# Inverse transform by halves of the rows, and an output that is added to in memory

**Trace summary.** How to read it: one execution, slowest core, us unless ns; L and a number is a source line. 1 busy time by engine, 2 the same in 40 slices (tenths; PEclk the granted TensorE clock), 3 DMA queues, 4 the chain that set the end, 5 groups by cost and what they waited for, 6 DMA issues and landing times.

```text
span 783.3 us, 15678 instructions; the slowest of 8 cores (778.2 to 783.3 us)
## 1 busy us (share of the span) xinstructions
PE 719.9 (92%) x4383; PEld 570.4 (73%) x4383; DVE 606.2 (77%) x921; ACT 447.8 (57%) x1032; POOL 340.0 (43%) x299
## 2 busy tenths in 40 slices
PE   1599999999789999997899989999999999999976
PEld 1589888898679999896799878888874545444433
DVE  5989999995177788776466499998743999999972
ACT  1466766676347666665355556665546656665533
POOL 4011010110025555555154477765551766777672
PEclk9899999999889999999999999999999999999988
DMA  7993333332535555551000111122210332322332
GB/s 187 231 265 96 101 94 93 107 96 69 148 121 162 175 176 176 164 175 43 28 1 15 41 41 43 41 68 68 82 41 13 94 96 80 108 82 92 98 99 76
DMA packets 56259, 78.05 MB, mean 100 GB/s; under 512 B 5096, under 2 KB 23280, under 8 KB 56176
## 3 DMA queue, kind: packets, MB, share of 16 engines
q1 hardware_dynamic: 51072, 68.11, 28.4%
q0 software_dynamic: 5104, 8.93, 4.8%
HBM read 51.86 MB, written 25.17 MB: 98 GB/s over the span
## 4 chain that ended last, share of the span: by engine, by line
PE 86%; DVE 6%; issue 5%; ACT 2%; DMA 1%; DVEq 0%; POOL 0%; ACTq 0%; SPq 0%; POOLq 0%
PE bank L784 7%; PE bank L640 4%; PE bank L698 4%; PE bank L868 4%; PE bank L793 4%; PE bank L675 4%; PE bank L794 4%; PE bank L662 4%; PE bank L861 4%; PE bank L669 4%; PE bank L642 4%; PE bank L751 3%; PE bank L773 3%; PE bank L816 3%; PE bank L765 3%
## 5 line engine op out<-in xcount | busy, mean ns | idle before, releaser
L1367 DVE SCALAR_TENSOR_TENSOR ring<-plane_a,taps,ring 128x1024 f32<-128x1024 f32 x112 | 179.4, 1606 | 15.0 <-ACT ring L1024 10.0
L1145 DVE SCALAR_TENSOR_TENSOR ring<-plane_a,taps,ring 128x1024 f32<-128x1024 f32 x105 | 132.7, 1276 | 6.6 <-PE bank L642 4.3
L1518 POOL TENSOR_TENSOR ring<-ring 128x512 f32<-128x512 f32 x31 | 62.7, 2022 | 67.4 <-DVE ring L1417 67.4
L1477 POOL TENSOR_TENSOR ring_r<-ring,ring_r 128x512 fp32r<-128x512 f32 x31 | 39.9, 1287 | 114.6 <-ACT ring_r L954 114.6
L1456 POOL DMA_DIRECT2D ring_r<-in_patches x32 | 16.9, 535 | 150.7 <-PE bank L642 150.7
L1507 POOL TENSOR_TENSOR ring<-ring 128x260 f32<-128x260 f32 x32 | 39.7, 1240 | 94.2 <-DVE ring L1348 94.2
L784 PE MATMUL bank<-ring,squares 128*128 128x260 f32 x256 | 61.6, 384 | 3.1 <-DVE ring L1348 3.1
L784 PEld LDWEIGHTS bank<-ring,squares 128*128 128x128 f32 x256 | 47.8, 190 | 21.1 <-issue 15.5
L1524 POOL TENSOR_TENSOR ring<-ring 128x512 f32<-128x512 f32 x31 | 59.3, 1912 | 6.3 <-POOL ring L1518 6.3
L1348 DVE TENSOR_TENSOR ring<-ring,bank 128x260 f32<-128x260 f32 x128 | 45.8, 419 | 19.7 <-ACT ring L1005 16.2
L640 PE MATMUL bank<-ring,plane_a 128*128 128x128 f32 x256 | 58.2, 310 | 0.0
(11 more groups left out here) (182 smaller groups left out, 1934.1 us busy)
## 6 DMA issues: line engine op xcount, KB each, us to landing
ring<-x_scratch SPq DMA_DIRECT2D x64, 256.0 KB, 2.6
ring_r<-in_patches POOLq DMA_DIRECT2D x32, 256.0 KB, 3.2
q_scratch<-ring SPq DMA_DIRECT2D x32, 256.0 KB, 2.0
ring<-q_scratch SPq DMA_DIRECT2D x32, 256.0 KB, 2.8
ring<-in_x SPq DMA_DIRECT2D x32, 256.0 KB, 3.1
x_scratch<-ring SPq DMA_DIRECT2D x32, 256.0 KB, 2.0
out<-ring SPq DMA_DIRECT2D x32, 256.0 KB, 3.1
plane_a<-in_x SPq DMA_DIRECT2D x14, 512.0 KB, 10.0
```

The costliest lines, as they stand in the source:

```text
L1145: v.scalar_tensor_tensor(out=eight(parts(n)), in0=tap_rows(n, own[m]), scalar=taps0[:, own[m]:own[m] + 1], in1=eight(parts(n) if m else se ...
L1367: v.scalar_tensor_tensor(out=eight(convs_v(n)), in0=tap_rows(n, own[m]), scalar=taps1[:, own[m]:own[m] + 1], in1=eight(convs_v(n)), op0=AL ...
L1518: g.tensor_tensor(flat(base(t)), flat(base(t)), flat(x1_again(t)), ALU.add).then_inc(base_done, 1)
```

**Timings so far.**

| | before |
|---|---|
| median of 3 runs | 786.18 us |
| the profiled execution, slowest core | 784.86 us |
| its span in the trace | 783.3 us |
| PE busy | 719.9 us (92%) |
| DVE busy | 606.2 us (77%) |
| ACT busy | 447.8 us (57%) |
| POOL busy | 340.0 us (43%) |
| chain of waits, share of PE | 86% |
| HBM read, written | 51.86 MB, 25.17 MB |

**Task.**

```python
def _L0_conv_ref(x, qkv_w, proj_w, proj_b, conv_w, conv_b, ln_g, ln_b):
    ...
    e = conv_general_dilated(x + pf[None], conv_w, ..., feature_group_count=Cx) + conv_b[None, :, None, None]
    ...
    out = jnp.einsum('bhnd,bhde->bhne', q, context) * d_inv
    out = out.transpose(0, 2, 1, 3).reshape(Bx, N, Cx)
    out = out @ proj_w.T + proj_b
    return out.transpose(0, 2, 1).reshape(Bx, Cx, Hx, Wx) + x

def _L1_conv_ref(x, W_qkv, W_dw, W_proj_s, scale_s, W_ff1, W_ff2, W_proj_f, W_gsf, b_gsf, W_gfs, b_gfs):
    ...
    v_s_conv = conv_general_dilated(v_s, W_dw, padding='SAME', feature_group_count=c, ...)
    attn = jax.nn.softmax(jnp.einsum('bhcn,bhdn->bhcd', q, k) * scale_s, axis=-1)
    out_s = jnp.einsum('bhcd,bhdn->bhcn', attn, v).reshape(b, c, h, w)
    out_s = conv1x1(W_proj_s, out_s + v_s_conv)
    xf = jnp.fft.rfft2(x, norm='ortho')
    spatial_weights = conv1x1(W_ff2, jax.nn.gelu(conv1x1(W_ff1, x), approximate=False))
    freq_weights = jnp.fft.rfft2(spatial_weights, norm='ortho')
    out_f = jnp.fft.irfft2(xf * freq_weights, s=(h, w), norm='ortho')
    out_f = conv1x1(W_proj_f, out_f)
    gate_f = jax.nn.sigmoid(conv1x1(W_gsf, out_s) + b_gsf[:, None, None])
    gate_s = jax.nn.sigmoid(conv1x1(W_gfs, out_f) + b_gfs[:, None, None])
    return x + out_s * gate_s + out_f * gate_f
```

**Modification.**

`row_cos` and `row_sin` become one matrix `row_back` of 64 cosines and 64 sines. `rows_back` makes one product a channel where it made two that were summed, and its result holds, for each column frequency, the sums with the cosines and with the sines of half the rows. `columns_back` makes an even and an odd half from these with two matrices, and `join_halves` on VectorE adds and subtracts them into a chunk at the top of the image and one at its bottom. GpSimd packs one tensor and not two, with two small corrections. The chunks of v, of the convolution and of the last stage are therefore taken from the two edges of the image inward. Two of the four copies that split the s columns go from VectorE to ScalarE. Seven pairs of chunks have their taps in the frequency stage where six had (49 taps, 63 in the last stage), and the making of v begins earlier. The first projections of the last stage are put at the end of the frequency stage. The second stage stores x1 both to the scratch tensor and to the output; the last stage's reload of x1 and its addition on GpSimd are gone, and GpSimd issues the store of y, which adds to what is in the output.

```diff
+    cosines = [(np.cos, 0)]
+    for t in range(STEPS):
+        cosines += [(np.cos, 2 * t + 1), (np.cos, 2 * t + 2), (np.sin, 2 * t + 1), (np.sin, 2 * t + 2)]
+    sq["row_back"] = np.stack([wave(2 * np.pi * k * m / H) for wave, m in cosines[:H]], 1)
     scale = 1.0 / np.sqrt(float(PIX)) ** 3
-    weight = np.where((kr == 0) | (kr == W // 2), 1.0, 2.0).T * scale
-    wc = k[None, :].astype(f)
-    sq["col_inv"] = np.concatenate([weight * np.cos(2 * np.pi * kr.T * wc / W),
-                                    2 * scale * np.sin(2 * np.pi * ki.T * wc / W)], 0)
+    f_of, w_of = np.arange(HALF)[:, None], k[None, :].astype(f)
+    re = np.where(f_of == 0, 1.0, 2.0) * scale * np.cos(2 * np.pi * f_of * w_of / W)
+    im = 2 * scale * np.sin(2 * np.pi * f_of * w_of / W)
+    im[0] = scale * np.cos(np.pi * w_of[0])
+    sq["col_inv_a"] = np.concatenate([re, im], 0)
+    sq["col_inv_b"] = np.concatenate([-im, re], 0)
...
+def edge(t):
+
+    return STEPS - 1 - t // 2 if t % 2 else t // 2
+
+
+def edge_pair(e):
+
+    return PAIRS - 1 - e // 2 if e % 2 else e // 2
+
+
+def pair_of(t):
+
+    return 2 * (t // 4) + t % 2
+
+
+def chunks_for(e):
+
+    n = edge_pair(e)
+    rows = range(max(2 * n - 1, 0), min(2 * n + 3, STEPS))
+    return 1 + max(2 * c if c < STEPS // 2 else 2 * (STEPS - 1 - c) + 1 for c in rows)
...
-        first_v, double_v, early_pairs = 9, 23, 6
+        first_v, double_v = 3, 29
+        early_pairs, first_tap = 7, 10
+        late_first, late_steps = 4, 25
...
                 sp.dma_start(x1_d[chunk_of(t)], flat(x1_out(t))).then_inc(x1_stored[t % 2], 16)
+                sp.dma_start(image_rows(out, chunk_of(t)), flat(x1_out(t))).then_inc(out_seeded[t % 2], 16)
...
-            def reload_x1(t):
-
-                if t < 2:
-                    all_done(sp, rows_made)
-                done(sp, base_done, t, 2)
-                sp.dma_start(flat(x1_again(t)), x1_d[t]).then_inc(x1_reloaded[t % 2], 16)
-
-            def store_y(t):
-                if t < STEPS - 1:
-                    done(sp, y_done, t)
-                else:
-                    sp.wait_ge(last_y_done, 1)
-                sp.dma_start(image_rows(out, t), flat(y_out(t))).then_inc(y_stored[t % 4], 16)
...
-                    o = bank[:, 6, k * 128:(k + 1) * 128]
-                    mm(o, flat(left(t, 0))[:, k * 128:(k + 1) * 128], square("row_cos"), start=True, stop=False)
-                    last = mm(o, flat(left(t, 1))[:, k * 128:(k + 1) * 128], square("row_sin"),
-                              start=False, stop=True)
+                    last = mm(bank[:, 6, k * 128:(k + 1) * 128], flat(left(t))[:, k * 128:(k + 1) * 128],
+                              square("row_back"), start=True, stop=True)
...
+            def ahead(t):
+
+                if t == STEPS - 3:
+                    project_s(0)
+                if t == STEPS - 2:
+                    make_gate_f(0)
+                    project_s(1)
+
+            skewed([(0, columns), (0, make_one_v), (1, rows), (3, rows_back), (3, ahead), (0, make_other_v)])
...
             def columns_back(t):
 
                 done(pe, y_gathered, t)
-                done(pe, outf_copied, t, 1)
-                for k in range(4):
-                    last = mm(bank[:, 1, k * 128:(k + 1) * 128], flat(y_in(t))[:, k * 128:(k + 1) * 128],
-                              square("col_inv"), start=True, stop=True)
+                done(pe, outf_done, t, 1)
+                for r in range(4):
+                    last = mm(bank[:, 1, r * 128:(r + 1) * 128], flat(y_in(t))[:, r * 128:(r + 1) * 128],
+                              square("col_inv_a" if r < 2 else "col_inv_b"), start=True, stop=True)
                 last.then_inc(outf_turned, 1)
+                if t == 0:
+                    mm(bank[:, 4, 0:128], ring[:, first_y, 0:128], square("col_inv_a"), start=True, stop=True
+                       ).then_inc(first_row_made, 1)
 
             def project_f(t):
 
-                done(pe, outf_copied, t)
+                done(pe, outf_done, min(t + 1 - t % 2, STEPS - 1))
+                if t == 1:
+                    pe.wait_ge(first_row_done, 1)
                 done(pe, gated, t, 2)
                 done(pe, gate_s_done, t, 1)
-                mm(bank[:, 2 + t % 2, :], weight("proj_f"), flat(outf(t)), start=True, stop=True)
-                mm(bank[:, 4, :], weight("gate_fs"), flat(outf(t)), start=True, stop=True).then_inc(outf_made, 1)
-
-            def project_s(t):
-
-                if t == 0:
-                    pe.wait_ge(small_dve, 12)
-                    all_done(pe, v_saved)
-                pair_done(pe, conv1, t)
-                done(pe, weighted_s, t, 3)
-                mm(four(bank[:, s_bank(t), :]), mix[:, :], rows_of(inner_a, t), start=True, stop=False)
-                mm(bank[:, s_bank(t), :], weight("proj_s"), flat(conv_v(t)), start=False, stop=True).then_inc(out_s_made, 1)
-
-            def make_gate_f(t):
-
-                done(pe, out_s_done, t)
-                done(pe, gate_f_done, t, 1)
-                mm(bank[:, 6, :], weight("gate_sf"), flat(out_s(t)), start=True, stop=True).then_inc(gate_f_made, 1)
-
-            skewed([(0, project_s), (0, columns_back), (0, make_gate_f), (1, project_f)])
+                mm(bank[:, 3 + t % 2, :], weight("proj_f"), flat(outf(t)), start=True, stop=True)
+                mm(bank[:, 6, :], weight("gate_fs"), flat(outf(t)), start=True, stop=True).then_inc(outf_made, 1)
+
+            skewed([(1, after(2, project_s)), (0, columns_back), (1, after(1, make_gate_f)), (2, project_f)])
...
+            def split_upper_s(t):
+
+                done(act, cols_made, t)
+                done(act, rows_made, t, 2)
+                cols = bank[:, 1, :].rearrange("p (k n) -> p k n", n=128)
+                op(blocks(t1s(t), KW)[0:HALF, :, :], cols[0:HALF, :, 0:KW], ACT.Copy)
+                op(blocks(t2s(t), KW)[0:HALF, :, 1:KW - 1], cols[0:HALF, :, KW:128], ACT.Copy).then_inc(split_upper, 1)
...
+            def copy_half(t):
 
                 done(act, outf_turned, t)
-                done(act, outf_made, t, 2)
-                op(flat(outf(t)), bank[:, 1, :], ACT.Copy).then_inc(outf_copied, 1)
+                op(flat(half_a)[:, t % 2 * 256:t % 2 * 256 + 256], bank[:, 1, 0:256], ACT.Copy).then_inc(half_copied, 1)
...
-                v.tensor_copy(one[0:HALF, :, :], cols[0:HALF, :, re])
                 v.tensor_copy(one[HALF:128, :, 1:KW - 1], cols[HALF:128, :, im])
-                v.tensor_copy(two[0:HALF, :, 1:KW - 1], cols[0:HALF, :, im])
-                v.tensor_copy(two[HALF:128, :, :], cols[HALF:128, :, re]).then_inc(split_s, 1)
+                v.tensor_copy(two[HALF:128, :, :], cols[HALF:128, :, re]).then_inc(split_lower, 1)
...
+            def join_halves(t):
+
+                p = t // 2
+                done(dve, half_copied, t)
+                if t % 2 == 0:
+                    done(dve, outf_made, 2 * p - 4)
+                else:
+                    done(dve, outf_made, 2 * p - 3)
+                a = flat(half_a)[:, t % 2 * 256:t % 2 * 256 + 256]
+                first, second = (2, 1) if t % 2 == 0 else (0, 3)
+                high_1, high_2 = outf_high(p), outf_high(p if t % 2 == 0 else p + 1)
+                v.tensor_tensor(flat(outf_low(p))[:, t % 2 * 256:t % 2 * 256 + 256], bank[:, 1, 256:512], a, ALU.add)
+                last = v.tensor_tensor(flat(high_1)[:, first * 128:first * 128 + 128], a[:, 0:128], bank[:, 1, 256:384], ALU.subtract)
+                if t < STEPS - 1:
+                    last = v.tensor_tensor(flat(high_2)[:, second * 128:second * 128 + 128], a[:, 128:256], bank[:, 1, 384:512],
+                                           ALU.subtract)
+                last.then_inc(outf_done, 1)
...
+            skewed([(0, taps_ahead), (0, join_halves), (0, taps_on), (3, before_last(gate_out_f)),
+                    (3, before_last(gate_out_s)), (0, taps_end)])
...
-                one, two = blocks(left(t, 0)), blocks(left(t, 1))
-                mid = slice(1, KW - 1)
-                g.tensor_tensor(one[:, :, 0:KW], rr, ii, ALU.subtract)
-                g.tensor_tensor(one[:, :, KW:128], ri[:, :, mid], ir[:, :, mid], ALU.add)
-                g.tensor_tensor(two[:, :, 0:KW], ri, ir, ALU.add)
-                g.tensor_tensor(two[:, :, KW:128], ii[:, :, mid], rr[:, :, mid], ALU.subtract).then_inc(packed, 1)
+                spectrum, edges = blocks(left(t)), ring[:, prod(t, 0), 4 * KW:4 * KW + 8].rearrange("p (k n) -> p k n", n=2)
+                mid, ends = slice(1, KW - 1), slice(0, KW, KW - 1)
+                g.tensor_tensor(edges, ri[:, :, ends], ir[:, :, ends], ALU.add)
+                g.tensor_tensor(spectrum[:, :, 0:KW], rr, ii, ALU.subtract)
+                g.tensor_tensor(spectrum[:, :, KW:128], ri[:, :, mid], ir[:, :, mid], ALU.add).then_inc(pack_chain, 1)
+                done(pool, pack_chain, t)
```

(114 more changed lines are left out.)

154 lines of the change are left out of this document (75 added, 79 removed).

**Forecast.** The prediction took TensorE and VectorE to be full together in the frequency stage and about equally full in the last stage. It summed 786 - 25 - 7 + 1 to about 755 us, between 740 and 773 with 8 chances in 10.

**After the run.** Slower: a run takes 2.2% more time than it did.

The changed kernel takes 800.69 us (median of 4 runs), the kernel before in the same comparison 785.63 us. The ratio is 1.022, with a 95% interval from 1.0151 to 1.0289: slower beyond the noise, by about 15 us; whether by more than 2% stays open. Some executions of these kernels fell in a slower state, in which cores of one die show a lower granted clock, and comparisons leave them out (here one of the kernel before, 809.91 us, without which its median is 785.09 us).

What follows compares the result with a forecast made beforehand.

Steps and rivals of the forecast that it cites:

- The frequency stage, 25 us of gain: Frequency stage: halved rows back save TensorE 0.89 us a chunk, 28 us over 32 chunks; counted as 25 us, both engines near 5.5.
- The last stage, 7 us of gain: Last stage: TensorE stays about 5.7 us a chunk, VectorE needs about 6.0 in chunks with taps; net gain 7 us.
- 8 us lost to it, against 15 won: Last stage: VectorE's excess over TensorE costs some 8 us; early first projections and a shorter stall near the end win about 15.
- the taps were forecast at 1.5 us: Last stage, VectorE: without GpSimd's addition of x1, taps shorten from 1.76 to 1.5 us; 63 take 95 us where 70 took 123.
- the three additions at 0.8 us: Last stage: three additions join VectorE's work, by size about 0.8 us a chunk.
- The second store of x1, "at most 2 us": Second store of x1: it has free bandwidth and costs at most 2 us.
- The rival that was named: Last stage: GpSimd-issued adding stores delay its final additions and VectorE; 7.0 us a chunk, about 797 us; chance of slower 0.04.

**Why the prediction was wrong.**

The prediction was 755 us, from 740 to 773; measured were 800.69. The main cause is a closed loop of waits in the last stage, about 30 us, which the prediction did not look for: each of three engines waits in turn for the next, and the chain comes back to its start. Here the joining is `join_halves`, and the gate products are `gate_out_f` and `gate_out_s`, all on VectorE. With the order of VectorE's work in that stage changed alone, the gate products ahead of the joining, the kernel took 773.64 us and the stage 172.2 us from its first to its last columns back; with the change as it was made, 202.1 us.

**The frequency stage, 25 us of gain: right in its mechanism, 5 us too much.** Its premise held where TensorE had no wait: the step from one chunk to the next fell from 6.18 to 5.29 us, the 0.89 us of the halved product back over rows. VectorE, relieved of two copies, could nearly follow: averaged over 31 steps a chunk fell from 6.24 to 5.65 us, with TensorE idle for 7.8 us of these steps where it had been idle for 3.1, and its waits for VectorE's four products rose from 3.1 to 6.0 us. On the slowest core one of these waits, of 2.28 us, was followed by a lower granted clock (0.55 from 451.4 to 455.2 us): eight products over rows took 3.68 us where they take 1.75. Two projections and a gate's projection of the last stage were also moved to the end of this stretch; by their pieces in the chain (two of 1.10 and 0.86 us, one of 0.86 to 1.10 us) that is close to 5 us of matmuls. From the start of the stage to the first columns back it took 191.9 us after 211.4, so 19.5 us were won. No run separates what each of these took from the 25.

**The last stage, 7 us of gain: wrong, and this is the step that failed.** The prediction counted work engine by engine: TensorE 5.7 us a chunk, VectorE 6.0 us, so VectorE a little ahead and 8 us lost to it, against 15 won. The counts themselves were good: the taps were forecast at 1.5 us and took 1.44, the three additions at 0.8 us and took about 1.0 (0.42 and twice 0.28). But the stage took 6.85 us a chunk as long as there were taps, with both engines busy 32.83 of 40 us. What the count left out is the order. The projection of chunk t (`project_s`) reuses the bank that the gate product of chunk t-3 frees; that gate product is now issued one pass of the loop ahead of it, where it had been two, and behind the joining, and the joining waits, over ScalarE's copy of a half, for columns back, which TensorE issues behind the projection of the pass. The loop closes once in every pass, and its length is the sum of its links on three engines' queues: TensorE, ScalarE and VectorE. TensorE waited 27.1 us for this gate product, and 3.1 us once the gate products stood ahead of the joining. Two readings bound the loop's length without its tap. In the same trace the stage's last chunks, which have no taps, follow at 5.66 us (ScalarE's copy begins at 776.59, 782.25 and 787.91 us), with VectorE idle for 3.65 us before the joining and TensorE without a wait before its projection; so 5.66 us is TensorE's own work, and the loop is no longer than that (6.85 less the tap's 1.28 us gives 5.57, an estimate). And with only the tap that stood between the joining and the gate products moved behind them, single turns fell from 6.85 to 5.65 us, the stretch from the first to the last columns back from 202.1 to 183.5 us and the time to 785.56 us (one execution). With the loop open, by the gate products put ahead of the joining, that stretch is 11.7 us shorter than in the kernel before, and the end behind it 8.3 us longer: 3.4 us won together where 7 were forecast. The Trainium skill says in "Perfetto Trace Analysis" (Optimization Strategy) that a gap that repeats on the engine that should be saturated can mean too little SBUF or PSUM for the next tile. This trace has such a gap, up to 1.1 us before TensorE's projection, 25 times and 27.1 us in all, and the wait is for one of three PSUM banks; the waits fell to 3.1 us in all with the same three banks, by the order alone. More banks were not tried.

**The stretch at the end: not in the sum.** From the last columns back to the end there are 21.2 us where there were 12.6. The adding of the stores accounts for 2.8 us of it: with stores that overwrite, the stretch took 18.4 us. The other 5.8 us fit the deeper order, which no run tried alone: the last projection (`project_f` of chunk 31) now runs two chunks behind its columns back and starts at 797.25 us, 9.8 us after the last columns back, where it came 4.2 us after them before (774.90 after 770.7).

**The second store of x1, "at most 2 us": wrong in size.** It cost 6 to 9 us. Added alone to the kernel before, it moved the start of the frequency stage from 374.0 to 380.6 us and the time by 1.0%; taken out of the changed kernel, it moved that start back to 373.9 us, and with the store kept and only the adding gone the kernel took 799.70 us where it took 790.95 without both. The prediction took the store for nearly free because bandwidth was free. There was some: between 210 and 370 us the DMA engines of the slowest core were busy for 0.45 of the time before and 0.70 in the changed kernel. But loads landed later, on the slowest core q after 4.5 us in place of 2.8 and x after 5.5 in place of 3.1, and TensorE waited 16.6 us for q there where it had waited 1.9. In the kernel before with the store added, the eight cores waited 5.6 to 9.2 us for q; in the changed kernel without it, 1.4 to 3.6. SyncE issues the load of q behind the second store, in the same queue; how much is this order and how much the slower landing was not separated. The last stage does not give this back, though it lost a reload of the same size: before, all of the 67.4 us that GpSimd sat idle ahead of its addition of x1 were ended by VectorE's gate product, none by the load.

**The rival that was named** was that adding stores issued by GpSimd hold up the last stage, to 7.0 us a chunk and 797 us. Its number was nearly the outcome, by luck; its mechanism was not: with stores that overwrite, the last stage stayed at 200.9 us and the kernel at 799.70 us, and with the adding stores in place and only VectorE's order changed the stage took 172.2 us.

**What to carry to other kernels.**

Sum the work of each engine, but when a change moves a stage to another lag or adds a consumer that waits on a fresh result, also walk each buffer's reuse wait once around: if the way from a use to the release that allows the next use takes only one pass, its links on all engines add up, and the sum must be below the busiest engine's time, with that engine's other work fitting between. Two engines that become idle together, with a chain that changes engines several times a chunk, is how it looked here; moving the releasing operation ahead of the waiting one in its engine's order opened it, for 27 us of 801. A second store of data that is at hand was not free where the same queue carried loads that were needed soon: it cost 6 to 9 us with the DMA engines busy for 0.63 to 0.70 of the time. Look at landing times and at who waits for them, and not at the share of bandwidth alone.

**What the runs showed that was not expected.**

GpSimd's final addition (128x512, two inputs from SBUF) took 2.10 us at its median in the changed kernel, where it began beside one of VectorE's taps, and 1.25 to 1.27 us in the kernel whose only difference is that VectorE takes the gate products ahead of the joining; in the turns between 649 and 662 us there it began during the joining, whose additions read one side from PSUM. In "SBUF — State Buffer" (Who interferes with whom) the Trainium skill says that a VectorE instruction with two SBUF inputs contends with a GpSimd instruction that reads SBUF. These durations agree.

Something like it shows on the smallest instructions. GpSimd's corrections of the packed spectrum in the frequency stage, 8 and 4 numbers a partition (L1588 and L1592 of the changed kernel), took between 0.20 us and 1.16 us, median 1.06 and 1.00, while the last one of 4 numbers (L1593) always took 0.20:

```profile
L1588 POOL TENSOR_TENSOR ring<-ring x32: 206/1057/1165, 405.9 to 579.0; 128x8 f32<-128x8 f32 x32
...
L1593 POOL TENSOR_TENSOR ring<-ring x32: 198/204/208, 407.7 to 580.9; 128x4 f32<-128x4 f32 x32
```

So an instruction that does almost nothing can cost GpSimd 1 us there. In the trace the long ones end with the tap that was running when they began: L1588 runs from 513.10 to 514.16 us and the tap from 512.82 to 514.09, L1592 from 515.67 to 516.67 and the tap from 514.94 to 516.62. That it is VectorE's tap that holds them was not tried. It was off the path: TensorE's rows back (L815) never waited for the packed spectrum.

The second stage with the added store ended at different times on the eight cores: from 376.1 to 393.5 us in the profiled execution of the changed kernel, where the kernel before kept them between 371.9 and 375.7 us; the slowest core is what the metric sees. The two cores beyond 390 us are of that one execution: in the profiled executions of the four other kernels with this store the latest core was at 383.9 to 386.5 us. Why some cores suffer more was not tried.
